# Attention scores in smaller stacks: one copy chain for four heads of a unit instead of eight

## The chip, the cores and the metric

The kernel runs on the 8 cores of one Trainium2 chip. Each core computes one of 8 sequences with the same program and the cores exchange nothing. The metric is the device time of the slowest core, in microseconds.

## The reference

Input x is 8 x 1024 x 256, float32. The output is x plus an attention part of its layer norm, and then plus a mixture of experts of the layer norm of that.

```python
def _forward(x, params):                      # NUM_LEVELS = 3, CHUNK0 = 128, OVERLAP = 64
    chunk = min(CHUNK0, L)
    for level in range(NUM_LEVELS):
        stride = chunk - OVERLAP
        outs = [_mha(cur[:, i:min(i + chunk, L)], *params[level]) for i in range(0, L, stride)]
        cur = jnp.concatenate(outs, axis=1)[:, :L]
        chunk *= 2
# _mha: 8 heads of 32; qkv = x @ Win.T + bin_; softmax(q k^T / sqrt(32)) v; @ Wout.T + bout
# experts: 8 routed (two by sqrt(softplus(logits))) and one shared, each silu(x W1 + b1) W2 + b2
```

Windows have 128, 256 and 512 tokens. What each level has to compute follows from the level above: 7 windows of 128, 4 of 256 and 2 of 512.

## The kernel before, in words

**Tiling.** Each level has two units: windows that together fill up to 512 columns (4 and 3 windows in level 0, 2 and 2 in level 1, 1 and 1 in level 2). The eight heads of a unit are two groups `hg` of four. A group has four *steps* in levels 1 and 2 and in the first unit of level 0, three in the second: a step is a window and 128 of its keys.

**Operations of a unit**, as the plan names them:
- K and Q (L1010 on PE): products of tokens and weights in three passes (high x high, high x low, low x high parts of the numbers). ScalarE writes the high parts to the tile `pack` (L700), VectorE the low ones (L807). V likewise goes to `v_sb` (L705).
- The *stack* (L545, SyncE): twelve DMAs, three pairs of parts by four heads of a group's place, copy `pack` to `stacked`, so that one product over 96 rows gives a score in all three passes. Each DMA carries both head groups, 256 KB. Two stacks exist, one for each unit `u`.
- S (L1061): scores with the queries on the partitions, from the high parts alone in `pack`, on 32 rows of the array. Only their maxima are wanted: VectorE reduces each bank (L815). MT (L1069) transposes the unit's maxima, VectorE negates and splits them (L822, L825), and two DMAs (L552) put them as rows 96 and 97 of the stack's query side.
- ST (L1083): a burst, 512 columns of scores with the keys on the partitions, 98 rows, into one of two PSUM banks; ScalarE takes the exponential (L719) into `probs`. A step has 1, 2 or 4 bursts (level 0, 1, 2).
- PS and PV (L1106): sums of the exponentials, and the weighted values, four heads side by side on 32 columns of the array each. INV (L837 to L841) and NORM (L850, L852, and L641 on GpSimd) divide and split the result into `xt_hi` and `xt_lo`, from which the next level's K starts (it waits for `on_lo`).
- PT, PB, PC (L1134, L1141, L1147) multiply one level's output weights into the next level's input weights. PR, PW1, PWO, PX prepare the experts; PX loads x, rw2 and sw2, 2.1 MB (L586 to L588). OP is the output projection, HOOK a place for experts' tasks.

**Order.** `attention_plan` writes one list, and every engine walks it from start to end (`walk`), doing its share of each item. So each engine is in order, SyncE too: a DMA's place in its queue is the item's place in the plan. `ahead` lists the preparation of a unit (K, Q of both groups, V, all S, one MT); `spaced` deals it out among the bursts of the unit before, between the start and end that `SLOT` gives; `weighted_sums` orders a unit's bursts and puts PS and PV of a step between those of the next. The first burst of a unit waits for the whole stack of the unit (12 x 16 counts of `stack_in`) and its two rows (`rows_in`).

**Banks.** Items other than bursts take turns on two or four banks (`bank_no`), and wait for the last reader of theirs.

## Time and profile before

| | us |
|---|---|
| three runs, median (lowest, highest) | 367.72 (367.4, 368.22) |
| the profiled execution | 367.32 |
| its span, from the first instruction to the last, on the slowest core | 365.5 |
| PE (TensorE matmul) busy | 325.2 (89%) |
| DVE (VectorE) busy | 196.4 (54%) |
| ACT (ScalarE) busy | 126.4 (35%) |
| POOL (GpSimd) busy | 54.0 (15%) |
| mean granted TensorE clock of this core | 0.879 of 2.4 GHz |

All eight cores lie between 359.4 and 365.5 us at a clock of 0.879 to 0.896. PEld is TensorE's weight load, SPq the queue of SyncE. Matmul records overlap, since each lasts until its results are written: the rate is read from start to start.

### The profile page before, as it was taken

The page shows a single profiled execution, that of the slowest core. Times are in us where ns is not written, and L with a number is a line of the kernel's source. Part 1 is how long each engine was busy: PE and PEld are TensorE (multiplying, and loading weights), DVE is VectorE, ACT ScalarE, POOL GpSimd, SP SyncE. Part 2 cuts the span into 40 slices and gives each one's busy share as a digit, 9 for nine tenths or more (in the row PEclk, how much of TensorE's full clock was granted, in tenths as well). Part 3 has the DMA queues.
Part 4 walks back from the last instruction along what each step waited for, and adds up shares of the span by engine and source line. Part 5 has one row for each costly group of instructions (what it writes and reads, how often), then busy time and mean ns, then how long its engine had stood idle before and what let it go on. Part 6 is the DMA issues. An engine that isn't in the chain of part 4 may idle for free.

```text
span 365.5 us, 5402 instructions; the slowest of 8 cores (359.4 to 365.5 us)
## 1 busy us (share of the span) xinstructions
PE 325.2 (89%) x2018; PEld 212.8 (58%) x2018; DVE 196.4 (54%) x447; ACT 126.4 (35%) x234; POOL 54.0 (15%) x65
## 2 busy tenths in 40 slices
PE   7298998999699975699896999989989999999896
PEld 3198676587597541555544643325355487878685
DVE  1462336566512795075862348773474638939270
ACT  1230343331024620232133444444657406334150
POOL 1810001100000001000101000931230222030400
PEclk9787798996659965578586999999999999999999
DMA  6829788019642947149200194000000000000000
GB/s 153 269 47 216 144 176 173 4 35 213 123 111 44 215 93 212 35 93 208 46 2 4 38 213 96 2 4 0 2 1 2 1 2 30 0 31 2 29 0 29
DMA packets 16268, 28.28 MB, mean 77 GB/s; under 512 B 3005, under 2 KB 10867, under 8 KB 16243
## 3 DMA queue, kind: packets, MB, share of 16 engines
q1 hardware_dynamic: 16243, 27.94, 34.1%
q8 instruction: 16, 0.26, 0.3%
q14 instruction: 9, 0.07, 0.1%
HBM read 7.78 MB, written 1.05 MB: 24 GB/s over the span
## 4 chain that ended last, share of the span: by engine, by line
PE 60%; DVE 13%; issue 12%; DMA 5%; SPq 3%; POOL 3%; ACT 3%; POOLq 0%; DVEq 0%; ACTq 0%
PE f L1010 10%; PE a L1010 9%; PE sum L1106 7%; PE o L1106 7%; PE st L1083 5%; DVE mx L815 5%; PE st1b L1083 5%; PE a L1061 3%; PE f L1061 3%; SPq L545 3%; DMA bouts_sb<-bout 2%; DMA stacked<-pack 2%; PE a L1211 2%; PE f L1147 2%; POOL cw L664 2%
## 5 line engine op out<-in xcount | busy, mean ns | idle before, releaser
L719 ACT ACTIVATE probs<-st 128x512 f32<-128x512 f32 (+2 forms) x55 | 32.2, 585 | 67.6 <-PE st L1083 67.3
L815 DVE TENSOR_REDUCE mx<-f 128x1 f32<-128x512 f32 (+3 forms) x58 | 37.1, 674 | 20.4 <-PE a L1061 10.7
L641 POOL TENSOR_TENSOR xt_lo<-o_n,xt_hi 128x512 fp32r<-128x512 f32 (+2 forms) x12 | 14.2, 1179 | 206.5 <-DVE xt_hi L852 206.5
L719 ACT ACTIVATE probs<-st1b 128x512 f32<-128x512 f32 (+2 forms) x55 | 32.1, 583 | 32.8 <-PE st1b L1083 32.8
L815 DVE TENSOR_REDUCE mx<-a 128x1 f32<-128x512 f32 (+3 forms) x54 | 34.9, 673 | 14.0 <-PE a L1061 11.7
L1083 PE MATMUL st<-stacked 98*128 98x256 f32 (+2 forms) x92 | 30.2, 397 | 11.4 <-issue 10.5
L1083 PEld LDWEIGHTS st<-stacked 98*128 98x128 f32 x92 | 16.4, 208 | 33.8 <-issue 18.1
L1106 PE MATMUL o<-probs,v_sb 128*32 128x512 f32 (+4 forms) x368 | 35.1, 457 | 1.0 <-ACT probs L719 1.0
L1106 PE MATMUL sum<-probs,ones 128*32 128x512 f32 (+4 forms) x368 | 35.5, 461 | 0.5 <-ACT probs L719 0.5
L1083 PE MATMUL st1b<-stacked 98*128 98x256 f32 (+2 forms) x92 | 29.0, 385 | 0.0
L1061 PE MATMUL a<-pack 32*128 32x256 f32 (+2 forms) x84 | 26.0, 415 | 3.1 <-DVE mx L815 2.4
L1061 PE MATMUL f<-pack 32*128 32x128 f32 (+2 forms) x100 | 24.4, 396 | 1.1 <-DVE mx L815 0.9
L1083 PEld LDWEIGHTS st1b<-stacked 98*128 98x128 f32 x92 | 16.3, 211 | 10.9 <-issue 9.5
L972 DVE SCALAR_TENSOR_TENSOR late<-late 128x256 f32<-128x256 f32 x36 | 15.1, 420 | 11.3 <-ACT late L765 11.1
L1061 PEld LDWEIGHTS a<-pack 32*128 32x128 f32 x84 | 12.8, 202 | 13.6 <-DVE mx L815 7.1
L664 POOL TENSOR_TENSOR cw<-sp,half 128x16 f32<-128x16 f32 x4 | 11.6, 2900 | 54.7 <-DVE sp L963 54.7
L1061 PEld LDWEIGHTS f<-pack 32*128 32x128 f32 x100 | 12.5, 200 | 11.2 <-issue 5.0
L807 DVE SCALAR_TENSOR_TENSOR pack<-f,bcol,pack 128x512 fp32r<-128x512 f32 x8 | 6.0, 750 | 19.5 <-ACT pack L700 19.5
L1147 PE MATMUL f<-late 128*128 128x512 f32 (+1 forms) x32 | 14.5, 602 | 1.2 <-DVE pack L807 0.7
L1010 PE MATMUL f<-xt_hi,wl_hi 128*128 128x448 f32 (+3 forms) x24 | 10.9, 454 | 4.5 <-DVE xt_lo L799 4.5
L1106 PEld LDWEIGHTS o<-probs,v_sb 128*32 128x32 f32 x368 | 9.4, 117 | 9.3 <-issue 5.4
L807 DVE SCALAR_TENSOR_TENSOR pack<-a,bcol,pack 128x512 fp32r<-128x512 f32 x8 | 6.0, 751 | 14.4 <-ACT pack L700 14.4
(249 smaller groups left out, 641.5 us busy)
## 6 DMA issues: line engine op xcount, KB each, us to landing
stacked<-pack SPq DMA_DIRECT2D x72, 256.0 KB, 6.1
late<-winT SPq DMA_DIRECT2D x3, 768.0 KB, 7.9
late<-rw SPq DMA_DIRECT2D x2, 512.0 KB, 6.0
late<-x SPq DMA_DIRECT2D x1, 1024.0 KB, 8.1
late<-rw SPq DMA_DIRECT2D x1, 1024.0 KB, 10.5
out<-late SPq DMA_DIRECT2D x4, 256.0 KB, 2.2
late<-woutT SPq DMA_DIRECT2D x3, 256.0 KB, 7.4
probs<-x SPq DMA_DIRECT2D x1, 512.0 KB, 6.2
```

The source lines that it names most:

```text
L545: sy.dma_start(stacked[32 * r:32 * r + 32, :, u, g, :, :].bitcast(F32), pack[32 * g:32 * g + 32, kp:qp + 1:qp - kp, :, :]).then_inc(stack_ ...
L641: gp.tensor_tensor(xt_lo[:, hg, u * BANK:u * BANK + cu], o_n[:, 0:cu], xt_hi[:, hg, u * BANK:u * BANK + cu].bitcast(F32), ALU.subtract)\
L664: gp.tensor_tensor(cw[:, 0, :, :], sp[:, 5, :, :], half[:, :, :], ALU.pow).then_inc(cw_c, 1)
L719: ac.activation(dst, src, ACT.Exp, scale=SCALE).then_inc(exp_done, 1)
L807: ve.scalar_tensor_tensor(per_window(pack[:, lo, hg, 0:n], l, u).bitcast(F32R), windows(bk[:, :], l, u), bias, per_window(pack[:, hi, hg, ...
L815: ve.tensor_reduce(mx[:, u, m0:m0 + len(tiles)], bk[:, 0:len(tiles) * levels[l].width].rearrange("p (t k) -> p t k", t=len(tiles)), AX_X, ...
L972: ve.scalar_tensor_tensor(tanh, tanh, 1.0, hs[:, e, :], ALU.add, ALU.mult).then_inc(t1_done, 1)
L1010: last = te.matmul(dst, a(k), c(k), start=(n == 0), stop=(n == 3 * KD - 1))
L1061: last = te.matmul(bk[:, t * lev.width:(t + 1) * lev.width], pack[rows, Q_HI, hg, j * P:(j + 1) * P].bitcast(F32R), pack[rows, K_HI, hg, c ...
L1083: last = te.matmul(st_bank[(k - 1) % 2][:, c * lev.width:(c + 1) * lev.width], kst[u][:, g, hg, c0 + kt * P:c0 + (kt + 1) * P], qst[u][:, ...
L1106: last = te.matmul(dst[32 * g:32 * g + 32, col:col + qv], v_sb[:, u, j, 32 * h:32 * h + 32] if kind == "PV" else ones[:, :], pr[:, g, 0:qv ...
L1147: last = te.matmul(bk[:, 0:cn], wout_st[l - 1][:, k, m * P:(m + 1) * P], win_st[l][:, k, c0:c0 + cn], start=(k == 0), stop=(k == KD - 1))
```

## The change

A stack now belongs to one head group of one unit. With `number` h = 4l + 2u + hg there are twelve; they rotate through three slots (`slot`, h mod 3) and `pack` through two. Each is copied by twelve DMAs of 128 KB right after its own Q, and has its own MT with 16 rows of maxima. Maxima items are called SP: for h in `FROM_PACK` they are computed as before from `pack` on 32 rows; for h = 6, 7, 9, 10, 11 from the stack, on 96 rows, after it has landed. Bursts are numbered otherwise: a cell is one burst bank for each of four heads (ST with g = 0 to 3), up to 512 columns, that is 4, 2 or 1 steps of a group; then come PS and PV of the cell before. The tokens `xt_hi` and `xt_lo` get a second buffer (by level). The plan is written out by hand, cell by cell. All six banks outside `o` and `sum` are dealt out by last use before the first burst and after the last.

```diff
+    def bursts(self, u):
+        steps = self.steps(u)
+        return [steps[b:b + self.per_burst] for b in range(0, len(steps), self.per_burst)]
...
+def maxima_of(levels, l, u, hg):
+    return [("SP", l, u, hg, c, g) for c in range(len(levels[l].chunks(u))) for g in range(4)]
...
+    def cell(k, *between):
+        l, u, hg, n = cells[k]
+        for g in range(4):
+            plan.append(("ST", l, u, hg, n, g))
+            plan.extend(between[g] if g < len(between) else [])
+            if k >= FIRST_OUT and g % 2:
+                plan.append(("HOOK", ROOMS[g // 2]))
+        sums()
+        ends = n == len(levels[l].bursts(u)) - 1
+        owed.extend([("PS", l, u, hg, n)] + ([("INV", l, u, hg)] if ends else []) + [("PV", l, u, hg, n)]
+                    + ([("NORM", l, u, hg)] if ends else []))
+
+    plan += [("T1", 0), ("T1", 1)] + K[0] + Q[0] + K[1] + S[0] + Q[1] + MT[0] + S[1] + fill(("PT", 1)) + V[0, 0]
+    plan += MT[1] + fill(("PB", 1)) + prep[1][:2]
+    cell(0, K[2], Q[2], prep[1][2:3], prep[1][3:])
+    cell(1, S[2], K[3], Q[3], MT[2])
+    cell(2, S[3], V[0, 1][:1], V[0, 1][1:], MT[3])
+    cell(3, fill(("PT", 2)), [], K[4], Q[4])
+    sums()
+    plan += S[4][:4] + K[5] + V[1, 0] + S[4][4:] + Q[5] + MT[4] + fill(("PB", 2)) + prep[2][:2]
+    cell(4, prep[2][2:3], S[5][:4], prep[2][3:], K[6])
+    cell(5, Q[6], S[5][4:], [], MT[5])
+    cell(6, K[7], [], Q[7], S[6][:2])
+    cell(7, S[6][2:4], S[6][4:6], S[6][6:7], S[6][7:] + MT[6])
+    cell(8, V[1, 1][:1], S[7][:2], V[1, 1][1:], S[7][2:4])
+    cell(9, K[8], S[7][4:6], Q[8] + S[7][6:], MT[7])
+    cell(10, K[9], S[8][:4], Q[9], V[2, 0][:1])
+    cell(11, S[8][4:8], [], V[2, 0][1:], S[8][8:12])
+    sums()
+    plan += S[8][12:] + fill(("PR",)) + MT[8] + fill(("PW1",))
+    more = {(8, 1): K[10], (8, 2): Q[10], (9, 0): fill(("PWO",)), (9, 1): K[11], (9, 2): Q[11], (9, 3): V[2, 1][:1],
+            (10, 0): V[2, 1][1:]}
+    for h in range(8, 12):
+        for n in range(4):
+            after = S[h + 1][4 * n:4 * n + 4] if h < 11 else []
+            x = [after[g:g + 1] for g in range(4)]
+            x[1] = x[1] + more.get((h, n), [])
+            if (h, n) == (9, 1):
+                x[3] = x[3] + fill(("PX",))
+            if 4 * h + n - 20 == FIRST_OUT:
+                x[0], x[2] = x[0] + [("OP", 0)], x[2] + [("OP", 2)]
+            if h < 11 and n == 3:
+                x[3] = x[3] + MT[h + 1]
+            cell(4 * h + n - 20, *x)
...
+FIRST_OUT, ROOMS = 21, (1.0, 1.0)
+FROM_PACK = (0, 1, 2, 3, 4, 5, 8)
...
-        pack = sb("pack", [P, 4, 2, BANK])
-        stacked = sb("stacked", [98, 2, 2, 4, 2, BANK], F32R)
+        pack = sb("pack", [P, 2, 4, BANK], F32R)
+        stacked = sb("stacked", [P, 3, 2, 4, BANK], F32R)
...
-                if kind == "Q" and op[3] == 1:
+                if kind == "Q":
+                    h = number(*op[1:])
                     sy.wait_ge(a_dve, a_dve_no[op])
+                    if h >= 3:
+                        sy.wait_ge(st_ready, last_st(h - 3))
                     for r, (kp, qp) in enumerate(STACKED):
                         for g in range(4):
-                            sy.dma_start(stacked[32 * r:32 * r + 32, :, u, g, :, :].bitcast(F32),
-                                         pack[32 * g:32 * g + 32, kp:qp + 1:qp - kp, :, :]).then_inc(stack_in[u], 16)
+                            sy.dma_start(stacked[32 * r:32 * r + 32, slot(h), :, g, :].bitcast(F32),
+                                         pack[32 * g:32 * g + 32, h % 2, kp:qp + 1:qp - kp, :].bitcast(F32))\
+                                .then_inc(stack_in[slot(h)], 16)
...
+                    if h in FROM_PACK:
+                        pe.wait_ge(hi_done, hi_no[("Q", l, u, hg)])
+                    else:
+                        pe.wait_ge(stack_in[slot(h)], STACK * (earlier(h) + 1))
...
+                        if h in FROM_PACK:
+                            rows = slice(32 * g, 32 * g + 32)
+                            last = te.matmul(dst, pack[rows, h % 2, Q_HI, j * P:(j + 1) * P],
+                                             pack[rows, h % 2, K_HI, c0:c0 + lev.width], start=True, stop=True)
+                        else:
+                            last = te.matmul(dst, stacked[0:96, slot(h), 1, g, j * P:(j + 1) * P],
+                                             stacked[0:96, slot(h), 0, g, c0:c0 + lev.width], start=True, stop=True)
...
+                    if (b, g) == (0, 0):
+                        pe.wait_ge(stack_in[slot(h)], STACK * (earlier(h) + 1))
+                        pe.wait_ge(rows_in[slot(h)], 32 * (earlier(h) + 1))
```

## Rows read from the trace of the kernel before

**Rows 1.** By stretch: busy PE, PEld, DVE, ACT, POOL; clock, DMA share, GB/s.

```profile
0.00:49.95 49.95, 38.87 (x190) 29.26 (x190) 18.88 (x38) 12.26 (x19) 10.49 (x23) 0.83 0.69 162
49.95:70.70 20.75, 18.96 (x203) 12.87 (x202) 11.71 (x23) 6.50 (x12) 2.55 (x2) 0.92 0.63 131
70.70:103.70 33.00, 29.36 (x235) 24.96 (x234) 18.33 (x35) 7.40 (x14) 1.72 (x2) 0.78 0.59 125
103.70:149.30 45.60, 36.20 (x246) 22.14 (x246) 23.74 (x41) 15.59 (x26) 2.54 (x2) 0.72 0.53 126
149.30:194.90 45.60, 41.27 (x242) 23.77 (x242) 28.07 (x48) 12.55 (x22) 1.43 (x2) 0.76 0.34 71
194.90:243.20 48.30, 47.91 (x237) 21.57 (x241) 26.21 (x43) 22.31 (x38) 12.67 (x4) 0.93 0.32 66
243.20:291.80 48.60, 44.66 (x287) 22.09 (x279) 27.39 (x90) 26.88 (x54) 10.04 (x12) 1.00 0.01 1
291.80:365.50 73.70, 67.98 (x393) 56.18 (x389) 42.03 (x130) 22.89 (x50) 12.52 (x20) 1.00 0.04 15
```

**Rows 2.** Order of time, PE, level 2: start, us, engine, line, what.

```profile
223.93 0.49 PE L1083 MATMUL st<-stacked 98*128 98x512 f32 x1
224.35 0.50 PE L1061 MATMUL a<-pack 32*128 32x512 f32 x2
224.78 0.50 PE L1083 MATMUL st1b<-stacked 98*128 98x512 f32 x1
225.22 1.06 PE L1106 MATMUL o<-probs,v_sb 128*32 128x512 f32 x8
...
269.45 0.40 PE L1083 MATMUL st<-stacked 98*128 98x512 f32 x1
269.69 0.28 PE L1010 MATMUL a<-x_hi,w_hi 128*128 128x256 f32 x1
```

**Rows 3.** Order of time, the DMA queue of SyncE.

```profile
79.45 11.45 SPq L545 DMA_DIRECT2D stacked<-pack  x12
...
136.40 0.40 SPq L586 DMA_DIRECT2D late<-x  x1
...
141.11 1.42 SPq L552 DMA_DIRECT2D stacked<-nm  x2
```

**Rows 4.** All issues of line 545: duration in ns, least, median, greatest.

```profile
L545 SPq DMA_DIRECT2D stacked<-pack x72: 585/1020/1557, 24.3 to 218.3; - x72
```

**Rows 5.** Busy time by stretch, while one unit's stack is copied.

```profile
79.45:96.00 16.55, 14.02 (x127) 10.97 (x127) 11.89 (x22) 2.78 (x5) 0.86 (x1) 0.79 0.93 192
```

**Rows 6.** Order of time, PE, around the first bursts of two units.

```profile
149.34 0.76 PE L1083 MATMUL st<-stacked 98*128 98x256 f32 x2 [7.02 <-issue]
...
240.82 0.27 PE L1069 MATMUL f<-ident,mx 128*32 128x128 f32 x1
...
244.68 0.47 PE L1083 MATMUL st<-stacked 98*128 98x512 f32 x1 [0.64 <-issue]
```

**Rows 7.** The chain that ended last, pieces of it: start, us, what.

```profile
68.21 2.85 PE f L1147 x8
...
75.45 2.47 PE f L1010 x12
...
98.64 5.25 PE f L1141 x24
...
210.10 1.41 PE f L1010 x12
```

**Rows 8.** Order of time, ACT, DVE and POOL: an exponential, a normalisation's first and last.

```profile
191.85 0.63 DVE L837 STREAM_TRANSPOSE o_n<-sum 128x448 uint32<-128x448 uint32 x1
...
194.60 1.14 POOL L641 TENSOR_TENSOR xt_lo<-o_n,xt_hi 128x448 fp32r<-128x448 f32 x1 [14.76 <-DVE xt_hi L852]
...
224.46 0.60 ACT L719 ACTIVATE probs<-st 128x512 f32<-128x512 f32 x1 [1.24 <-PE st L1083]
```

**Rows 9.** The page's costliest groups: reductions, busy and mean ns of one.

```profile
L815 DVE TENSOR_REDUCE mx<-f 128x1 f32<-128x512 f32 (+3 forms) x58 | 37.1, 674 | 20.4 <-PE a L1061 10.7
```

More of the change, by code:

```diff
@@ L84, in make_levels @@
     return levels[::-1]
-def spaced(chunks, side, start, end):
-    end = min(end, len(chunks))
-    price = [PRICE.get(op[0], 0.5) for op in side]
-    total, out, done, spent = sum(price), [], 0, 0.0
-    for c, some in enumerate(chunks):
-        out.append(list(some))
-        room = total if c >= end - 1 else max(0, c - start + 1) * total / max(1, end - start)
-        while done < len(side) and spent + price[done] / 2 <= room:
-            out[-1].append(side[done])
-            spent += price[done]
-            done += 1
-    return out
@@ L102, in ahead @@
-def ahead(levels, l, u):
-    lev = levels[l]
-    tiles = len(lev.steps(u))
-    values = [("V", l, u, v) for v in range(0, tiles, 2)]
-    out = [(kind, l, u, hg) for hg in range(2) for kind in "KQ"]
-    if u:
-        out, values = out + values, []
-    for hg in range(2):
-        chunks = -(-lev.unit_cols(u) // P // lev.heads_per_item)
-        scores = [("S", l, u, hg, c, g) for c in range(chunks) for g in range(4)]
-        half = len(scores) // 2
-        out += scores[:half] + values[hg:hg + 1] + scores[half:]
-    return out + [("MT", l, u)]
@@ L119, in weighted_sums @@
-def weighted_sums(levels, l, u):
-    lev, out, owed = levels[l], [], []
-    for hg in range(2):
-        steps = lev.steps(u)
-        for j in range(len(steps)):
-            items = [("ST", l, u, hg, j, i) for i in range(lev.items)]
-            half = (len(items) + 1) // 2
-            cut = 2 if len(owed) == 4 else 1
-            for k, it in enumerate(items):
-                out.append((owed[:cut] if k == half else []) + [it])
-            out[-1] += owed[cut:] if len(items) > half else owed
-            owed = [("PS", l, u, hg, j), ("PV", l, u, hg, j)]
-        owed = [owed[0], ("INV", l, u, hg), owed[1], ("NORM", l, u, hg)]
-    return out, owed
@@ L1086, in attn_op @@
+                    wait(pe, exp_done, k - 2)
+                    for s, (w, kt) in enumerate(lev.bursts(u)[b]):
+                        c0, qv, c = w * lev.width, lev.queries(lev.units[u][w]), g % 2 * BANK + s * lev.width
+                        last = te.matmul(st[:, c:c + qv], stacked[0:98, slot(h), 0, g, c0 + kt * P:c0 + (kt + 1) * P],
+                                         stacked[0:98, slot(h), 1, g, c0:c0 + qv], start=True, stop=True)
                     last.then_inc(st_ready, 1)
```

356 lines of the change are left out of this document (172 added, 184 removed).

## The prediction

> **What bounds the kernel now.** I read first the busy times by stretch [rows 1], then TensorE in order of time inside level 2 [rows 2], then the DMA queue of SyncE [rows 3 to 5], then what TensorE waited for at the edges of units [rows 6]. TensorE is busy in nearly every stretch, VectorE in about half, ScalarE less. So TensorE bounds, but in two manners. From 194.9 us on it runs at the high clock and without holes. Before that its mean granted clock is 0.72 to 0.83 in four of five stretches, a mixture of the levels 2.4 and 1.2 GHz, and it has holes: 103.7 to 194.9 is 91 us for level 1, although level 2 has twice the score columns and takes 97 (the stretches are cut at the first burst of each unit). The hole that shows most is 7.02 us ahead of the burst at 149.34 [rows 6]: its rows of maxima were issued at 141.11, behind 2.1 MB issued from 136.40 [rows 3]. A unit's maxima are thus a transfer at the end of SyncE's queue, and what stands ahead of it there counts. With nothing ahead, the transpose of the maxima at 240.82 lets the burst begin at 244.68, 3.86 us later [rows 6].
>
> **What the change does, part by part.** I count in 28 cells (4 in level 0, 8 in level 1, 16 in level 2) and in 12 stacks h (four heads of one unit each; h 0 to 3, 4 to 7, 8 to 11 by level).
>
> *Gain 1, mode switches in level 2.* A score of 512 columns next to a 32-row maximum costs 0.42 to 0.43 from start to start (223.93, 224.35, 224.78, 225.22), next to a full-array product 0.24 (269.45 to 269.69) [rows 2]. PS or PV of a step is about 1.0. A step now is 4 scores + 4 slots of maxima at 0.43 + 2.0 = 5.4. A new cell of h 9 to 11 with its maxima from the stack is 8 x 0.24 + 2.0 + 0.1 = 4.0. But the third score of a cell waits for the first one's exponential: 0.53 to its start (223.93 to 224.46) and 0.60 [rows 2, 8], so 1.2 instead of 0.95 into the cell; the fourth likewise. I take 4.2. Products put between use up this hole. Unit (2,0), 48.3 us today [rows 1], needs 8 x 4.2 + K, Q (4 x 1.42) + V (2 x 1.41 [rows 7]) - 2 for holes that they fill = 40: 8 less.
>
> *Gain 2, level 1.* At the high clock its eight cells need 8 x 4.0 (four scores of 2 x 256 columns 1.1, four maxima 0.9, both sums 2.0), K and Q of h 6 to 9 10.7 (a pair of 448 columns is 2.47 [rows 7]), V 5.6, what remains of the level-2 products 2.6, h 8's maxima 3.5 and small things 2.6: 57 us, against the 91 of today.
>
> *Cover at the start.* The prologue needs only h 0 and 1: after S0 (at 21.8) come Q1, MT0 (waits for VectorE until about 26), S1, PT, V, MT1, PB 5.2 [rows 7] and half of PC at the low clock, 5.2 (twice about 2.6; 2.85 for as much at the high clock [rows 7]). First burst at 42.2 instead of 49.95.
>
> *The price, twelve stacks through one queue.* A unit's 12 copies take the queue 11.45 us (from 79.45) and the DMA engines 16.55 us at 192 GB/s [rows 3, 5]. They become 24 of half the size: the same bytes, 8.2 us for a stack. SyncE walks the plan in order, and in it Q of a later stack stands ahead of MT of the stack whose burst comes next, at h 2 (Q3 before MT2), 4 (Q5 before MT4), 5 (Q6), 6 (Q7), 7 (Q8), 9 (Q10) and 10 (Q11, and PX before that). Behind each MT's DMA nothing moves: TensorE is in order, and the first burst of the stack, then all that follows, waits. The price from Q's last product: 1.53 to the first issue (77.92 to 79.45 [rows 7, 3]), 12 issues at 0.585 or more, 7.0 [rows 4], then the rows, issue 1.2 and landing about 1.7, 2.9 as in the 3.86 above: 11.4. The data give the same: 1.5 + 8.2 + 1.7. The bounds: 3.86 after MT, if the rows were not held up, and 1.5 + 12 x 1.02 (today's median issue [rows 4]) + 2.9 = 16.6, if halving the copies did not shorten an issue. I take 11.4, since the bytes halve and today's issues are held back by full engines.
>
> Even unhindered, MT is the last item of a cell, only the sums (2.0) follow, and 3.86 - 0.2 - 2.0 = 1.7 stay open at each of the eight later edges; MT itself waits 1 us for the last reduction (0.67 [rows 9]).
>
> **The ladder** (Q ends + 11.4 or MT + 3.9, whichever is later; a hole of several us is followed by the low clock, as after 149.34, where the stretch from 149.3 has 0.76 [rows 1]: 0.24 x 2 x 45.6 = 22 us at the low level, 11 lost, over some five places. I add 1.5 to 2.5 each):
> - Cell 0 at 42.2 has K2, Q2, PC. Q3 ends in cell 1 at about 52.9. Cell 2 (h 2): 64.2; TensorE was ready at 55.5, 8.7 idle. Today unit (0,1) starts at 70.7.
> - Cell 3: MT3 at about 71, start 75. Then PT2, K4, Q4, both sums, S4, K5, V, Q5 (ends 92), MT4, PB2 5.2, PC 5.2. Cell 4 at 103.6, with Q5 + 11.4 = 103.4. Today 103.75, but with 4.3 us less left to do (half of PC, S5). So the early start is all given back here.
> - Q6 ends 110.9: cell 6 at 122.3, 5 idle. Q7 ends 127.7; MT6 waits for VectorE, which has a normalisation and six reductions first (to 137): cell 8 at 141. K8 needs the output of h 5: from the end of PS to the end of xt_lo is 3.9 (191.85 to 195.74 [rows 8]), so K8 starts at 153.3, 3 idle. Q8 ends 157.2: cell 10 at 168.6, 6 idle. Cells 10 and 11 with K9, Q9, V, 12 maxima: 187; MT8 after VectorE's normalisation and four reductions at 191.7; cell 12 at 195.7. Today 194.9. So 57 us of work stand in 92: 27 idle, 8 of low clock.
> - Cell 14's Q10 ends 209.5: cell 16 at 220.9, 3.5 idle. PX is issued at about 228.3; its 2.1 MB hold the engines 11 us (136.40 to 149.34 less landing [rows 3, 6]); stack 11 follows, 8.2; MT10's rows land at about 249. TensorE is ready at 242.3. Cell 20 at 249. Today 244.7.
> - The last eight cells: scores 0.94 + sums 2.0 each 23.5, S11 3.8, output projection 2.8, experts' share 14, one edge 3, waits of the experts' chain 3 (5 today: 43.4 of work in 48.6), low clock 2: 52.6. They end at 301.6; today 291.8.
> - The rest is not touched: 73.7 [rows 1].
>
> Sum: 301.6 + 73.7 = 375.3 of span, and 367.32 - 365.5 = 1.8 around it: 377.1. The profiled execution is 0.4 below the median of 367.72. The decimals of the ladder mean nothing; I say **376**.
>
> At the high clock and with no hole the same ladder would end cell 27 at about 228, so 75 us hang on holes and clock, and the range must be wide.
>
> One rule bears on the maxima that stay on 32 rows. In the trace two of them share a slot of 0.43 (224.35, x2 [rows 2]), which is what the sum has. The Trainium skill, TensorE: Matmul & The Clock Gate, Part 3, says that four tiles of 32 rows in different row groups run together, 3.07 times as fast as one after another. The new plan has twelve places where four of them stand side by side on four banks; by the rule each would be 0.43 instead of 0.86 and the sum 5 us less, 371. The trace of before has no such four at the high clock that would decide it.
>
> **Rivals.**
> - *The rows don't wait so long.* If the rows of maxima are hardly held up by the stack ahead, the holes at cells 2, 6, 10, 16, 20 shrink from 8.7 + 5 + 6 + 3.5 + 6.7 = 30 to 1.7 each, 21 less, and with them some 8 of low clock: 347. For: gains 1 and 2 are plain in rows 1 and 2. Against: the 7.02 at 149.34 is such a wait, and 12 issues at 0.585 can't be got round.
> - *Half of it.* The copies issue at 0.4 to 0.5, as the load at 136.40 [rows 3], and the low clock comes back sooner: five holes 2 less, 10 of low clock less: 358. This and the last are the faster side.
> - *Issues do not shrink.* 1.02 each: five more us at cells 2, 6, 10, 16, and some at 4 and 20, 22 in all: 395 or so. Against: the minimum of 0.585 at twice the bytes.
> - *Even.* Holes a third smaller: 366.
> - *The clock stays down though the holes are as forecast.* Small products and 32-row maxima remain in levels 0 and 1: level 1 with 20 us more at the low clock costs 10: 386. For: 130 to 150 and 160 to 185 of before lie in stretches of 0.72 and 0.76. It decides if the clock of level 1 is below 0.8.
> - *The change does not do what it says:* five of twelve stacks give their own maxima, 64 of 112 items, all of level 0 and half of level 1 stay on 32 rows, so levels 0 and 1 gain little by it; that is in the sum.
>
> **How the numbers follow.** My forecast 0.40 (own range 369 to 382), clock down 0.12, issues not shrunk 0.06, even 0.10, half 0.20, rows not held up 0.12. Leaving out the two far ends gives a range of 350 to 389. A difference under 0.2%, 0.7 us, can't be told from none. Slower: 0.40 + 0.12 + 0.06 and a share of even, 0.60; the same 0.04; faster 0.36.
>
> **What would show it.** Each step has its place in the profile after. (1) SyncE's queue: 144 copies of 128 KB, about 0.6 each, and the rows' issue right behind a twelfth copy. (2) TensorE before the first bursts of h 2, 5, 7, 9, 10 idle 3 to 9 us. (3) Cells of level 2 between, 4.0 to 4.4 from PS to PS. (4) Level 1 with TensorE busy clearly below today's 77 of 91, at 0.8 or more of the clock when not just out of a hole. I am wrong if the first burst of h 10 comes before 240, or if that of h 4 comes before 97; and the far side is right if h 8 starts after 203.

## The result: 400.85 us, 8.8% slower

The changed kernel takes 400.85 us (median of 4 runs) against 367.9 of the kernel before on the same chip: ratio 1.0883, 95% interval 1.0857 to 1.0908. I had forecast slower, but 376 with a range that ended at 389. The direction was right and the size was not. Medians in this document are over all executions of a kernel, while ratios and intervals leave out those in the chip's slower state (one of 416.55 us here), and each ratio is to the kernel before as it ran beside that kernel (367.9 to 368.95 us).

The busy time by stretch, cut at the first bursts of h 0, h 2, h 4, h 6, h 8, h 10 and at the last sum (PE, PEld, DVE, ACT, POOL; then clock, DMA share, GB/s; it answers to rows 1):

```profile
0.00:41.64 41.64, 28.32 (x141) 20.77 (x141) 16.14 (x35) 8.67 (x12) 8.76 (x24) 0.84 0.68 171
41.64:66.07 24.43, 12.41 (x142) 10.50 (x142) 8.71 (x17) 7.55 (x14) 1.26 (x1) 0.84 0.69 149
66.07:112.70 46.63, 36.60 (x320) 30.57 (x321) 19.49 (x41) 8.98 (x18) 3.00 (x3) 0.75 0.33 70
112.70:153.80 41.10, 30.53 (x195) 20.38 (x195) 17.41 (x31) 12.42 (x22) 1.27 (x1) 0.75 0.46 106
153.80:210.10 56.30, 35.98 (x306) 27.00 (x303) 29.42 (x49) 14.99 (x25) 3.52 (x3) 0.83 0.27 58
210.10:261.10 51.00, 41.14 (x214) 22.77 (x215) 28.37 (x49) 21.23 (x40) 11.96 (x3) 0.91 0.43 107
261.10:325.30 64.20, 55.37 (x324) 32.43 (x324) 37.79 (x108) 27.07 (x55) 10.52 (x12) 0.89 0.01 2
325.30:399.10 73.80, 68.11 (x393) 56.30 (x389) 42.00 (x130) 22.92 (x50) 12.13 (x20) 1.00 0.04 15
```

Read it against [rows 1]. The first burst comes 8 us earlier than before, and from then on every stage gives something back: h 4 starts at 112.7 (before: 103.7), h 8 at 210.1 (194.9), the last sum is at 325.3 (291.8). In the second line TensorE is busy for half of the stretch. Level 1 (112.7 to 210.1) holds 66.5 us of busy TensorE in 97.4, before 77.5 in 91.2, so that TensorE is not busy for 30.9 us instead of 13.7. The last line is the one that nobody touched: 73.8, before 73.7.

The holes, in order of time on TensorE, at the first bursts of h 2, 4, 5, 7, 8, 9 and 10 and at K of h 5 (start, length, line, idle time and releaser; it answers to rows 6):

```profile
66.07 0.82 PE L1113 MATMUL st<-stacked 98*128 98x128 f32 x3 [12.02 <-issue]
...
90.71 0.74 PE L1023 MATMUL gen<-xt_hi,wl_hi 128*128 128x448 f32 x1 [2.96 <-DVE mx L827]
...
112.71 0.51 PE L1113 MATMUL st<-stacked 98*128 98x256 f32 x2 [3.52 <-issue]
...
134.68 0.76 PE L1113 MATMUL st<-stacked 98*128 98x256 f32 x2 [4.20 <-issue]
...
181.70 0.77 PE L1113 MATMUL st<-stacked 98*128 98x256 f32 x2 [6.93 <-issue]
...
210.12 0.76 PE L1113 MATMUL st<-stacked 98*128 98x512 f32 x1 [3.22 <-DMA stacked<-nm]
...
235.46 0.47 PE L1113 MATMUL st<-stacked 98*128 98x512 f32 x1 [4.95 <-issue]
...
261.12 0.48 PE L1113 MATMUL st<-stacked 98*128 98x512 f32 x1 [2.92 <-issue]
```

And SyncE's queue: the stacks of h 2 and 3 and the rows of h 2, the stacks of h 4 and 5 and the rows of h 4, the stack of h 6 and the rows of h 5 (it answers to rows 3 and 4):

```profile
46.33 17.09 SPq L550 DMA_DIRECT2D stacked<-pack  x24
63.47 1.22 SPq L557 DMA_DIRECT2D stacked<-nm  x2
...
84.72 24.68 SPq L550 DMA_DIRECT2D stacked<-pack  x24
109.45 1.23 SPq L557 DMA_DIRECT2D stacked<-nm  x2
...
124.28 7.75 SPq L550 DMA_DIRECT2D stacked<-pack  x12
132.07 1.23 SPq L557 DMA_DIRECT2D stacked<-nm  x2
```

This is the pattern of the forecast: each pair of rows stands right behind a twelfth or twenty-fourth copy, and the burst follows the rows by 2.6 to 3.3 us (63.47 to 66.07, 109.45 to 112.71, 132.07 to 134.68). A copy of 128 KB holds the queue 0.65 us where nothing but copies stand (7.75 / 12), against 1.02 for twice the bytes [rows 4].

### The profile page after: what moved, and what is told of

It reads as the page before. It is cut to its first block, busy times and chain, and to the rows that moved or that the text cites. A ratio compares the mean times of both kernels' runs of the same rounds, so it can differ in the third digit from the quotient of the medians.

```text
span 399.1 us, 5481 instructions; the slowest of 8 cores (392.3 to 399.1 us)
## 1 busy us (share of the span) xinstructions
PE 308.5 (77%) x2024; PEld 220.7 (55%) x2024; DVE 199.3 (50%) x459; ACT 123.8 (31%) x236; POOL 52.4 (13%) x66
## 4 chain that ended last, share of the span: by engine, by line
PE 53%; issue 23%; DVE 11%; POOL 4%; DMA 3%; SPq 3%; ACT 2%; POOLq 0%; DVEq 0%
PE gen L1023 18%; PE st L1113 7%; PE sum L1133 5%; DVE mx L827 5%; PE o L1133 4%; PE st L1240 3%; PE gen L1176 3%; PE gen L1083 3%; POOL cw L670 2%; DMA bouts_sb<-bout 2%; SPq L550 2%; PE st L1023 2%; PE gen L1170 2%; ACT pack L705 1%; PE gen L1240 1%
## 5 line engine op out<-in xcount | busy, mean ns | idle before, releaser
L727 ACT ACTIVATE probs<-st 128x512 f32<-128x512 f32 (+2 forms) x112 | 61.1, 575 | 120.1 <-PE st L1113 119.4
L827 DVE TENSOR_REDUCE mx<-gen 128x1 f32<-128x512 f32 (+3 forms) x110 | 68.7, 672 | 45.5 <-PE gen L1083 28.4
L1113 PE MATMUL st<-stacked 98*128 98x512 f32 (+3 forms) x184 | 54.8, 375 | 41.8 <-issue 38.1
L1113 PEld LDWEIGHTS st<-stacked 98*128 98x128 f32 x184 | 34.0, 218 | 66.5 <-issue 60.3
L1023 PE MATMUL gen<-xt_hi,wl_hi 128*128 128x448 f32 (+3 forms) x46 | 20.7, 450 | 11.1 <-DVE xt_lo L809 4.7
L1083 PE MATMUL gen<-stacked 96*128 96x512 f32 (+1 forms) x80 | 27.1, 386 | 1.7 <-DVE mx L827 1.7
L1240 PE MATMUL st<-late 128*128 128x256 f32 x108 | 25.4, 385 | 1.1 <-ACT probs L727 1.1
L1240 PEld LDWEIGHTS st<-late 128*128 128x128 f32 x108 | 19.8, 190 | 5.2 <-ACT probs L727 1.5
L705 ACT ACTIVATE pack<-gen,bcol 128x512 fp32r<-128x512 f32 x16 | 11.0, 688 | 32.2 <-PE gen L1023 32.2
L670 POOL TENSOR_TENSOR cw<-sp,half 128x16 f32<-128x16 f32 x4 | 11.6, 2903 | 65.3 <-DVE sp L975 65.3
L1133 PEld LDWEIGHTS o<-probs,v_sb 128*32 128x32 f32 x368 | 11.9, 117 | 14.4 <-issue 10.5
L1023 PE MATMUL gen<-xt_lo,wl_hi 128*128 128x448 f32 (+3 forms) x46 | 19.7, 429 | 0.0
L1023 PE MATMUL gen<-xt_hi,wl_lo 128*128 128x448 f32 (+3 forms) x46 | 19.4, 421 | 0.0
L1023 PE MATMUL gen<-x_hi,w_hi 128*128 128x256 f32 x56 | 18.8, 336 | 0.0
```

The costliest lines, as they stand in the source:

```text
L670: gp.tensor_tensor(cw[:, 0, :, :], sp[:, 5, :, :], half[:, :, :], ALU.pow).then_inc(cw_c, 1)
L705: ac.activation(per_window(dst, l, u), windows(bk[:, :], l, u), ACT.Identity, bias=bias).then_inc(hi_done, 1)
L727: ac.activation(queries(probs[:, (k - 1) % 2, g * BANK:(g + 1) * BANK]), queries(st[:, g % 2 * BANK:(g % 2 + 1) * BANK]), ACT.Exp, scale=S ...
L827: ve.tensor_reduce(mx[:, slot(number(l, u, hg)), t0:t0 + n], bk[:, 0:n * lev.width].rearrange("p (t k) -> p t k", k=lev.width), AX_X, ALU. ...
L1023: last = te.matmul(dst, a(k), c(k), start=(n == 0), stop=(n == 3 * KD - 1))
L1083: last = te.matmul(dst, stacked[0:96, slot(h), 1, g, j * P:(j + 1) * P], stacked[0:96, slot(h), 0, g, c0:c0 + lev.width], start=True, stop ...
```

## The experiments

Fourteen kernels ran. "Kernel 1" is the first of them, and so on. The first four change one thing each in the changed kernel.

**1. The rows of maxima on ScalarE's queue.** Only the two small DMAs of each stack go to another queue.

```diff
-                    for r in range(2):
-                        sy.dma_start(stacked[96 + r:97 + r, slot(h), 1, :, :].bitcast(F32), ...
+                    act.wait_ge(a_dve, a_dve_no[op])
+                    if h >= 3:
+                        act.wait_ge(st_ready, last_st(h - 3))
+                    for r in range(2):
+                        act.dma_start(stacked[96 + r:97 + r, slot(h), 1, :, :].bitcast(F32), ...
```

> Only the queue of the rows of maxima changes: the two rows of each stack are issued by ScalarE instead of SyncE, so they no longer stand behind the next stack's copies; the copies, the plan and TensorE's order stay. My theory (the rows are held up by the stack ahead of them in SyncE's queue): the holes ahead of the first bursts of h 2, 5, 7, 9 and 10 (12.0, 4.2, 6.9, 5.0 and 2.9 us in the changed kernel, 31 in all) shrink to about 1.7 each, 22 less, and up to 5 of low clock go with them: 374 to 380 against the changed kernel's 400.9, a ratio to the kernel before of 1.02 to 1.03. Rival A (the burst waits for its own stack's data, or the DMA engines are full, so that the rows land late from any queue): 397 to 402. Rival B (the clock of levels 0 and 1 stays low whatever the holes are): the holes go but the span falls by under 12: 388 to 395.

Measured: 378.57 us, ratio to the kernel before 1.0267 (1.0215 to 1.0318): 22.3 us faster than the changed kernel. TensorE at the same places (order of time):

```profile
53.98 0.49 PE L1114 MATMUL st<-stacked 98*128 98x128 f32 x3 [3.06 <-issue]
...
113.09 0.47 PE L1114 MATMUL st<-stacked 98*128 98x256 f32 x2 [2.20 <-issue]
...
153.71 0.47 PE L1114 MATMUL st<-stacked 98*128 98x256 f32 x2 [1.81 <-issue]
...
208.76 0.47 PE L1114 MATMUL st<-stacked 98*128 98x512 f32 x1 [2.35 <-issue]
...
236.11 0.47 PE L1114 MATMUL st<-stacked 98*128 98x512 f32 x1 [2.31 <-issue]
```

The holes at h 2, 5, 7, 9 and 10 fell from 31.0 to 11.7, and that at h 4, 3.52 before, is gone. The hole at h 8 stays (3.22, now 3.24). The rows waited for their place in the queue, not for bytes: their landing takes 2.3 us on the new queue (median; 1.9 before the edit), although the next stack is being copied meanwhile, as around the rows of h 2, issued at 50.33 (busy PE to POOL, clock, DMA share, GB/s):

```profile
50.30:54.00 3.70, 0.64 (x25) 0.40 (x17) 2.71 (x6) 0.00 (x0) 0.77 (x1) 1.00 0.96 208
```

Rivals A and B fall.

**2. The same aim by order alone.** The transpose of the maxima stands ahead of the next stack's Q at h 2, 4, 5, 7, 9 and 10; two of the six places are shown.

```diff
-    cell(1, S[2], K[3], Q[3], MT[2])
+    cell(1, S[2], K[3], MT[2], Q[3])
...
-    cell(5, Q[6], S[5][4:], [], MT[5])
+    cell(5, S[5][4:], [], MT[5], Q[6])
```

> Only the order changes: at h 2, 4, 5, 7, 9 and 10 the transpose of the maxima stands ahead of the next stack's Q, so that its rows are issued by SyncE ahead of that stack's copies. The same theory as for the rows on ScalarE's queue, by another edit: holes 20 less, but the transpose now waits for VectorE's last reduction without Q's products as cover (1 us at some of the six places), and the next stack leaves up to 3 us later: 377 to 384. If the stack's own data or the clock is what is late: 397 to 402.

Measured: 397.98 us (1.0779, 1.0708 to 1.0850), only some 3 us faster, where I had expected 17 or more. The holes moved to the other side of the same queue (TensorE's waits for the stacks' copies: us in total, times, longest):

```profile
PE gen L1083 <- DMA stacked<-pack: 24.2, 3, 9.2
```

SyncE waits in order for the rows too, so the next stack leaves late, and the maxima that are taken from stacks of h 6, 10 and 11 now wait for its data. Either order holds up one of the two; a second queue holds up neither.

**3. K of h 5 first**, and Q of h 5 ahead of V and of the last maxima of h 4.

```diff
-    plan += S[4][:4] + K[5] + V[1, 0] + S[4][4:] + Q[5] + MT[4] + ...
+    plan += K[5] + S[4][:4] + Q[5] + V[1, 0] + S[4][4:] + MT[4] + ...
```

> Only the order in the stretch between the bursts of h 3 and h 4 changes: K of h 5 stands ahead of the first four maxima of h 4 instead of behind them, so its bank does not wait for the first of these reductions, which VectorE gets to only behind two normalisations. My theory of the 8 us that this stretch took more than forecast (112.7 instead of 103.6 for the first burst of h 4): the wait of 2.96 at K5 and the low clock behind it are half of it, and Q5 and with it the stack's last copies leave earlier by as much: 3 to 6 us less, 395 to 398. Rival (VectorE's two normalisations and reductions are the path themselves; the wait only moves to the transpose of the maxima or to the next reduction): 400 to 402.

Measured: 395.19 us (1.0709, 1.0647 to 1.0772), 5.7 faster. From h 3's to h 4's first burst it takes 32.1 us (75.05 to 107.15), in the changed kernel 36.4 (76.31 to 112.71). SyncE's copies of h 4 and h 5:

```profile
83.46 18.90 SPq L550 DMA_DIRECT2D stacked<-pack  x24
102.40 1.23 SPq L557 DMA_DIRECT2D stacked<-nm  x2
```

The block of 24 copies lasted 24.68 us in the changed kernel since the second half had to wait for Q of h 5; here 18.90, and the rows behind it are issued at 102.40 instead of 109.45 (1.3 of these 7 us are this run's earlier start of h 3).

**4. Twice as many places for the experts' pieces in the last cells.**

```diff
-            if k >= FIRST_OUT and g % 2:
-                plan.append(("HOOK", ROOMS[g // 2]))
+            if k >= FIRST_OUT:
+                plan.append(("HOOK", 1.0))
```

> Only the number of places changes at which pieces of the experts' chain can be put into the last cells: behind each score group instead of behind every second one, 28 instead of 14. My theory of the last eight cells (64.2 us instead of the 52.6 forecast): the chain of the experts' routing reaches its GpSimd step too late, TensorE waits 1.7 for it and then stands at 0.50 of the clock for some 8 us; with more places it gets there earlier: 3 to 6 us less, 395 to 398. Rival (the places are not what limits, since the output projection starts the chain at the same slot): 399.5 to 402.

Measured: 406.3 us (1.1015, 1.0960 to 1.1070), 5.4 slower: theory and rival both fall. (Routing is the experts' choice of two of eight; VectorE computes the logarithm in it by a series.) VectorE now has steps of the logarithm in between h 11's reductions, and the transpose of h 11's maxima waits 3.12 us for the last of them, where it waited 1.00:

```profile
291.95 0.27 PE L1090 MATMUL gen<-ident,mx 128*16 128x128 f32 x1 [3.12 <-DVE mx L827]
```

**The next four** ask what is left of the 9.8 us by which kernel 1 is slower than the kernel before (378.57 against 368.76 beside it), and test one reading of the kernel before.

**5. Output projection one cell later** (on top of 1):

```diff
-            if 4 * h + n - 20 == FIRST_OUT:
-                x[0], x[2] = x[0] + [("OP", 0)], x[2] + [("OP", 2)]
+            if 4 * h + n - 20 == FIRST_OUT + 1:
+                x[0], x[1] = x[0] + [("OP", 0)], [("OP", 2)] + x[1]
```

The places for the experts' pieces begin one cell later as well.

> On top of the rows issued by ScalarE (378.6 us): the first output projection stands one cell later (first two places of the cell after), where the residual of h 9's output from GpSimd is there, and the experts' pieces begin one cell later too. My theory of the last eight cells (holes of 1 to 3 us, each with about 7 us of low clock behind it, are what they take over the forecast): the hole of 2.92 and about 2 of low clock go: 373.5 to 376.5. Rival (the experts' chain is the path: everything after the projection is one cell, 4 to 5 us, later, and the 12 places that are left are fewer): 378 to 384.

Measured: 377.0 us (1.0229, 1.0151 to 1.0307), between the two ranges, and its interval overlaps that of kernel 1, so that no gain is shown. The hole of 2.92 is gone and a wait of 1.72 for GpSimd's gates has become

```profile
275.71 0.60 PE L1218 MATMUL gen<-ident,cst 128*27 128x128 f32 x2 [4.96 <-POOL cst L671]
```

**6. No maxima from the stacks** (on top of 1):

```diff
-FROM_PACK = (0, 1, 2, 3, 4, 5, 8)
+FROM_PACK = tuple(range(12))
```

> On top of the rows issued by ScalarE (378.6 us): all maxima are taken from the packed 32-row form, none from the stacks. The prediction's gain 1: in level 2 a score and a maximum then cost 0.43 each from start to start instead of 0.24, 8 x 0.19 = 1.5 in each of the twelve cells that carry the maxima of h 9 to 11, and as much in the cells of h 6 and 7: 18 to 24 us more, 396 to 402. Rival (in cells with K, Q and V between them the mode switches vanish in the waits for the exponentials, so gain 1 is small): under 8 us more, 379 to 386.

Measured: 405.08 us (1.0992, 1.0916 to 1.1068), 26.5 slower than kernel 1 and above the range of both theories. The stretch from h 8's to h 10's first burst, and 20 us inside it; then the same stretch in kernel 1:

```profile
184.74:253.56 68.82, 65.51 (x215) 25.64 (x215) 31.86 (x50) 23.14 (x41) 11.87 (x3) 0.70 0.32 80
216.00:236.00 20.00, 19.59 (x62) 7.01 (x54) 10.09 (x18) 5.96 (x12) 8.01 (x3) 0.59 0.36 117
```

```profile
184.78:236.11 51.33, 44.18 (x215) 23.63 (x215) 30.55 (x50) 22.02 (x41) 11.96 (x3) 0.86 0.42 106
```

It takes 68.8 instead of 51.3 of kernel 1, at a mean granted clock of 0.70 instead of 0.86. An estimate from these means: at the full clock the stretches would be 0.70 x 68.8 = 48.2 and 0.86 x 51.3 = 44.1, so that some 4 of the 17.5 us between them are there at an equal clock and some 13 are the clock. Gain 1 was reckoned from slots alone (0.24 instead of 0.43). Taking the maxima from the stacks is worth more than that, and the larger part of it is clock, which gain 1 did not have.

In the 20 us of the second line TensorE is never idle for half a microsecond, and yet the granted clock is 0.59; products of 32 rows, scores and sums stand there in turn. So a hole is not the only thing that goes with the low clock. Such a sequence does not bring it about by itself either: in the kernel before, where the maxima come in part in pairs, 27 us of it ran at 1.00:

```profile
215.80:243.20 27.40, 27.27 (x143) 9.14 (x145) 21.82 (x37) 11.95 (x20) 11.84 (x3) 1.00 0.30 60
```

What makes the difference, the pairs or the 3.25 us hole ahead of h 8's first burst in kernel 6, no run separates.

**7. Four repairs together** (on top of 1): K of h 5 first; the transposes one to three places earlier in their cell, with the maxima 5, 5 and 6 to a cell; both sums ahead of h 8's transpose; the projection a cell later. The core of it:

```diff
-    cell(2, S[3], V[0, 1][:1], V[0, 1][1:], MT[3])
+    cell(2, V[0, 1][:1], MT[3], V[0, 1][1:], [])
...
-    cell(5, Q[6], S[5][4:], [], MT[5])
+    cell(5, [], MT[5], Q[6], [])
...
-            after = S[h + 1][4 * n:4 * n + 4] if h < 11 else []
+            after = S[h + 1][(0, 5, 10, 16)[n]:(5, 10, 16, 16)[n]] if h < 11 else []
...
-                x[3] = x[3] + MT[h + 1]
+                x[0] = MT[h + 1] + x[0]
```

> On top of the rows issued by ScalarE (378.6 us) four things together: K of h 5 ahead of h 4's first maxima (5.7 measured alone on the changed kernel); each transpose of the maxima stands one to three places earlier in its stack's last cell, so that scores and both sums cover the 3.6 us from VectorE's rows to the next stack's first burst (the holes of 3.1, 1.3, 2.2, 1.8, 3.2, 2.4 and 2.3 us); h 8's transpose has both sums ahead of it and the two weight products behind it; the first output projection one cell later (2.9). My theory (what is left against the kernel before is holes at edges, each followed by low clock, and not the cells' own work): 14 us of holes go to 4 and some 6 of low clock with them: 357 to 366, faster than the kernel before. Rival (VectorE's reductions are late at the earlier places, so the transposes wait instead and the burst's scores behind them with it): 370 to 377.

Measured: 380.41 us (1.0352, 1.0271 to 1.0434), no faster than kernel 1. It is 14 us above the range of my theory and 3 above the rival's, and the largest waits are not late reductions: the maxima that moved earlier now wait for the copies of their stack, and the experts' pieces for GpSimd.

```profile
126.17 1.19 PE L1087 MATMUL gen<-stacked 96*128 96x256 f32 x4 [5.02 <-DMA stacked<-pack]
...
185.28 0.76 PE L1117 MATMUL st<-stacked 98*128 98x512 f32 x1 [4.29 <-issue]
...
240.26 1.19 PE L1087 MATMUL gen<-stacked 96*128 96x512 f32 x2 [2.57 <-DMA stacked<-pack]
...
280.46 0.60 PE L1221 MATMUL gen<-ident,cst 128*27 128x128 f32 x2 [4.96 <-POOL cst L674]
```

**8. The kernel before, its rows of maxima on ScalarE's queue**, the same edit as 1.

> The kernel before, with only the queue of its rows of maxima changed: issued by ScalarE instead of SyncE. My theory: the hole of 7.02 us ahead of the burst at 149.34, where the rows stood behind 2.1 MB of another load, shrinks to under 2.5 and 2 to 3 us of low clock behind it go too: 360 to 364. Rival (the engines are full of those 2.1 MB, so that the rows wait there whatever queue they are in): 366.5 to 369.

Measured: 370.6 us (1.0064, 1.0026 to 1.0102), not faster. The theory falls, and the rival's mechanism holds, at a time 1.6 above its range:

```profile
142.28 1.15 ACTq L704 DMA_DIRECT2D stacked<-nm  x2
```

```profile
144.00:146.00 2.00, 0.00 (x0) 0.00 (x0) 1.56 (x3) 0.00 (x0) 0.29 (x1) 0.50 1.08 380
146.00:148.00 2.00, 0.00 (x0) 0.00 (x0) 0.00 (x0) 0.00 (x0) 0.97 (x1) 0.50 1.15 288
```

```profile
149.70 0.77 PE L1082 MATMUL st<-stacked 98*128 98x256 f32 x2 [6.22 <-issue]
```

The first line is the issue of the rows, the next two the stretches behind it, the last the burst. Nothing stood ahead of the rows in their queue, but the 16 engines were full (share 1.08 and 1.15, 380 and 288 GB/s) with the 2.1 MB, and the rows needed 6.8 us to land (the greatest of twelve; the median is 2.7). The trace of the kernel before had it already, in the landing times of its twelve rows (line 552):

```profile
DMA to landing us min/median/max: 2.2/2.2/7.5
```

One of them took 7.5 us, and a wait in the queue would have stood ahead of the issue and not behind it. The Trainium skill, DMA: Bandwidth & Descriptors, section Issuing engines are not separate DMA queues, says that transfers started by different engines run on the same 16 DMA engines and interleave, and that spreading them saves only the time of issuing, usually small beside the transfer. Kernels 1 and 8 agree with the first part from both sides: where time of issuing was the wait, 22.3 us were saved; where bytes were, nothing. That time was not small in the changed kernel: twelve copies hold the queue for 7.75 us, and one of them lands 2.4 us after its issue (median).

**9. Edits 1 and 3 together.**

> The two edits that helped, together: the rows of maxima issued by ScalarE (22.3 faster than the changed kernel) and K of h 5 ahead of h 4's first maxima (5.7 faster). If they act at different places, as I say: 371.5 to 374.5. If both only shorten the way to the first burst of h 4 and the rest is limited elsewhere: 376 to 379.

Measured: 377.65 us (1.0250, 1.0205 to 1.0295). They do not add, as the second of the two expectations had it: kernel 1 alone took 378.57. From h 3's to h 4's first burst kernel 1 takes 32.4, kernel 3 32.1, both together 32.2: each takes away the same 4 us. The late K and Q of h 5 counted because the stack's copies, and with them the rows, left later. Once the rows do not stand behind them, they cost nothing that can be told from noise.

**10. The holes filled.** On top of 9, products that nothing reads, where TensorE idles:

```diff
+                if kind == "WM":
+                    bk = bank_of(op)
+                    free(op)
+                    for _ in range(op[1]):
+                        te.matmul(bk[:, 0:BANK], ident[:, :], spread_tile(ident[:, :], BANK // P), start=True, stop=True)
```

> The same two edits, and TensorE is given products that nothing needs (one or two of 128x512 in a free bank) where it now idles: behind the sums at six edges between stacks, ahead of h 8's first burst, of K of h 8 and of the first output projection. They fill about half of each hole. My theory (each hole of 2 to 3 us is paid twice, in itself and in some 7 us at 0.50 of the clock behind it, 3.3 us each at seven places): with the holes filled the clock stays up: 8 to 18 us less than the same kernel without them, 355 to 365, which would beat the kernel before. Rival (the clock falls for another reason than these holes, or the extra products only delay what follows): the same as without them up to 8 us more, 372 to 382.

Measured: 371.63 us (1.0091, 1.0057 to 1.0124), 6.0 less than without them. The direction is as expected and the size below the 8 to 18 of my theory; it does not beat the kernel before. From h 8's first burst to the last sum the granted clock is 0.92 instead of 0.86.

**11. The kernel before, with the load of 2.1 MB moved.**

```diff
-LATER = {2: (("PR", "PW1", "PWO", "PX"), 8, 13)}
+LATER = {2: (("PR", "PW1", "PWO"), 8, 13), 3: (("PX",), 0, 2)}
```

> The kernel before, with only the load of 2.1 MB moved from the last chunks ahead of the burst at 149.34 to the first chunks behind it. With the rows on another queue that hole stayed at 6.2, and the rows took 6.8 us to land while 288 to 380 GB/s moved. My theory (the engines are full of these bytes, and the rows wait there, not in SyncE's queue): the hole shrinks to about 2, with 2 us of low clock: 361 to 364. Rival (the rows or the stack wait for something else): 366.5 to 369; it could be slower if the load now meets the next stack's copies.

Measured: 363.03 us (0.9857, 0.9814 to 0.9901), 1.4% faster than the kernel before and within the range of my theory. Its queue and its burst:

```profile
141.72 1.20 SPq L552 DMA_DIRECT2D stacked<-nm  x2
143.04 0.52 SPq L586 DMA_DIRECT2D late<-x  x1
```

```profile
144.68 0.47 PE L1083 MATMUL st<-stacked 98*128 98x256 f32 x2 [1.76 <-issue]
```

The hole of 7.02 [rows 6] is 1.76, and the burst begins 3.0 after the rows' issue instead of 8.2. The unit that follows is not disturbed by the load: 42.9 us, before 45.6 [rows 1].

**12. No experts' pieces in the last eight cells** (on the changed kernel; they all stand behind the last burst).

```diff
-            if k >= FIRST_OUT and g % 2:
-                plan.append(("HOOK", ROOMS[g // 2]))
...
-    steps = merged(plan, place_tasks(tasks[:cut], hooks[:-2]) + [tasks[cut:cover], tasks[cover:]])
+    steps = merged(plan, [[t for t in part if t[0] != "GAP"] for part in (tasks[:cover], tasks[cover:])])
```

> The changed kernel with no experts' pieces in its last eight cells: all of them stand behind the last burst. What the cells take without them splits the 64.2 us that were 11.6 over the forecast. By the forecast's own terms they are cells and sums 23.5, h 11's maxima 3.8, output projection 2.8, edge and waits 6: 36 to 38. My theory (their own work was sized rightly, the experts' share and the low clock behind its waits were not): 37 to 42 and a whole of 400 to 412, since the chain is then in the open behind the last burst. Rival (the cells themselves are slower than forecast, whatever stands among them): 45 to 50.

Measured: 421.35 us (1.1430, 1.1376 to 1.1485). The eight cells take 49.4, so the rival holds: the forecast's terms for them without the experts' pieces were too small. Two of h 11's cells, with nothing among them:

```profile
299.20 0.73 PE L1111 MATMUL st<-stacked 98*128 98x512 f32 x2
300.38 0.99 PE L1111 MATMUL st<-stacked 98*128 98x512 f32 x2 [0.45 <-ACT probs L725]
301.31 1.07 PE L1131 MATMUL sum<-probs,ones 128*32 128x512 f32 x8
302.19 1.04 PE L1131 MATMUL o<-probs,v_sb 128*32 128x512 f32 x8
303.16 0.73 PE L1111 MATMUL st<-stacked 98*128 98x512 f32 x2
```

From score to score 3.96 us (299.20 to 303.16), where I had 0.94 + 2.0. These are cells without maxima among them. The whole came out 9 us above my range, since behind the last burst TensorE waits 5.6 for VectorE and 8.1 for GpSimd in the routing chain, for which nothing is left to do meanwhile.

**13. The same with three of its holes filled** (three unneeded products ahead of h 10's first burst, three ahead of the projection, one ahead of h 11's first burst).

> The changed kernel without experts' pieces in its last eight cells (421.4 us; those cells took 49.5 from first burst to last sum), and TensorE is given unneeded products in three of the holes there: three ahead of h 10's first burst, three ahead of the first output projection, one ahead of h 11's first burst. My theory (6 of the 49.5 are low clock behind such holes, and these holes are the reason): the stretch takes 43.5 to 46 and the clock in it is above 0.95 instead of 0.87. Rival (the stretch is slow by the waits for the exponentials and for the residual of h 9, the clock is a by-product): 48.5 to 50.5.

Measured: 414.7 us (1.1263, 1.1190 to 1.1335). The stretch of the eight cells in kernel 12, and then in this one:

```profile
259.50:308.90 49.40, 42.48 (x229) 19.96 (x229) 18.57 (x32) 18.30 (x33) 2.54 (x2) 0.87 0.00 1
```

```profile
259.20:303.10 43.90, 40.46 (x237) 17.64 (x237) 18.26 (x32) 18.00 (x33) 2.54 (x2) 1.00 0.01 2
```

The clock is 1.00 instead of 0.87, and the stretch is 5.5 shorter, although more products are in it. This is the cleanest of the comparisons: idle time in these cells was paid for a second time in low clock, and work that nobody needs takes that second price away. A cell of h 10 with its four maxima of h 11 and nothing else takes 4.19 us here, from its first score to that of the next cell:

```profile
274.45 0.50 PE L1122 MATMUL st<-stacked 98*128 98x512 f32 x1
...
278.64 0.50 PE L1122 MATMUL st<-stacked 98*128 98x512 f32 x1
```

**14. Edit 11 and three unneeded products in the kernel before.**

> The kernel before with the load of 2.1 MB moved behind the burst at 149.34 (363.0 us) and one and two unneeded products of 128x512 in the holes ahead of the first bursts of the third and fourth next units (1.8 and 2.8 us). My theory: low clock of some 6 us behind each hole, 3 us lost at each, goes in part: 358 to 361. Rival (the clock there does not hang on these holes): 362.5 to 365.

Measured: 361.04 us (0.9830, 0.9779 to 0.9881), at the upper edge of what I expected. It is the fastest median of this study, but its interval overlaps that of 11, so that only the gain over the kernel before is shown, and not the step from 11.

## Why the prediction was right or wrong

**The order of events was right.** The queue shows 144 copies, 0.65 to 0.75 us each where the block has no wait in it, with the rows right behind the next stack; TensorE idled at h 2, 5, 7, 9 and 10 for 31.0 us in all, where the ladder had 30; kernel 1 took these holes away by moving nothing but the rows and won 22.3 us, where the first rival had 21 for holes and 8 for clock. Level-2 cells came at 5.3 to 5.6 from sum to sum with K or Q in them, as 4.2 and 1.42 had it. Gain 1 is there, but kernel 6 shows most of its worth to be clock and not slots.

That 31.0 stands so close to 30 is in part luck. At h 2 the hole was 12.0 and not 8.7: loads of parameters held the queue until 46.3, then 24 copies stood there without a break, and the burst came 14.4 us after Q's last product, where the ladder had 11.4. At h 10 it was 2.9 and not 6.7: the copies of h 11's stack (from 250.33, 8.1 us) did not wait for the 2.1 MB issued from 241.37. And one of the signs that I had set for the slow side came: h 8 started after 203, at 210.1.

**The sum was 23.7 us short at the last sum** (325.3 against 301.6). By the ladder's own segments: up to h 3's first burst +1.3, from there to h 4's +7.8, level 1 +5.3, h 8 to h 10 -2.3, the last eight cells +11.6. The step that failed is not the holes but two terms of the ladder for what stands between them, both too small:

- *"Then PT2, K4, Q4, both sums, S4, K5, V, Q5 (ends 92)."* It was summed up as if no item waited for another engine. Four maxima had just taken the four banks, and the first of them is reduced by VectorE only after two normalisations: K of h 5 waited 2.96, Q5 ended near 100, and with it the copies and the rows were late. Kernel 3, which moves K and Q of h 5 forward together, and kernel 1, which takes the rows out from behind the copies, each bring the stretch from 36.4 to 32.1 and 32.4, and kernel 9, with both, to 32.2: some 4 of the 7.8 are the late K and Q by way of SyncE's queue. How much of that is the wait at K and how much Q's place in the plan, no run separates. For the other 3.5 I have only the mean clock of 0.77 in that stretch (0.80 in kernel 9) and no run of its own; they stay open.
- *"The last eight cells: scores 0.94 + sums 2.0 each 23.5."* The terms listed there add up to 52.1, and I wrote 52.6. Kernels 12 and 13 split the 64.2. The experts' pieces and their waits add 14.8 (64.2 less 49.4), where I had 17. Low clock behind holes is 5.5, where I had 2. The remaining 43.9 stand against 33.1 (cells and sums 23.5, S11 3.8, projection 2.8, edge 3), and kernel 13's order of time places the 10.8 between them. The four cells of h 11, which have no maxima, take 3.96 and not 2.94, since their scores wait for the exponentials: 4. I had written this wait down myself (1.2 and more for the scores) and then left it out. The cells of h 10 are near their terms: 4.19 against 2.94 + 0.95. The last pair of sums stands behind the eighth cell and was not counted: 1.9. V of the last unit, 1.4, was forgotten. And the wait ahead of the projection for h 9's residual, 3.3, was not seen (in kernel 13 unneeded products stand in most of it). The 3 for an edge was right.

The split by runs says where time goes when the experts' pieces leave, and not where the low clock stood in the changed kernel. There the mean clock of 0.89 over 64.2 us means some 7 us lost (an estimate: 0.11 x 64.2), most of it from 297.5 to 308.5, behind the wait of 1.72 for GpSimd's gates, which the split counts with the experts.

**Level 1** was 5.3 over in small pieces: waits of transposes for VectorE of 1.3 to 2.2 at h 5, 6 and 7 where I had 1, and 0.75 of the clock up to h 6's first burst. The rival "the clock stays down though the holes are as forecast" named 0.8 as its mark, and the mean over level 1 is just that (0.75 and then 0.83), so it was partly the case; its 386 was still 15 short, as the last cells were not in it.

**The rival "issues do not shrink"** gave 395, nearest to the measured time, and its mechanism did not happen: the issues shrank from 1.02 to 0.65, where the ladder had 0.585. A time that fits is no evidence for the story behind it.

**The reading of the 7.02 us** in the first paragraph, that the rows' place in SyncE's queue made this hole, was wrong, by kernels 8 and 11. The rows were issued behind 2.1 MB, but it was the bytes in the engines and not the queue that held them. The same reading was right for the changed kernel: with the rows on a queue of their own among its 128 KB copies they land in 2.3 us (median), and the burst at 53.98 follows its rows by 3.65 although the engines are busy to 0.96 at 208 GB/s. So the share alone does not tell the two cases apart; what the engines move does. Why large loads hold the rows and these copies do not, no run here shows.

**Four 32-row maxima side by side.** The trace agrees with the rule of the Trainium skill (TensorE: Matmul & The Clock Gate, Part 3) that I had set beside the sum: in the changed kernel four of them with 512 columns take one slot of 0.43, from 192.26 to the next score at 192.69, at a granted clock of 1.00.

```profile
192.26 0.50 PE L1080 MATMUL gen<-pack 32*128 32x512 f32 x4
192.69 0.69 PE L1113 MATMUL st<-stacked 98*128 98x192 f32 x4
```

With slots like this one my sum would have been 371, further from the 400.85; what was missing lay in other terms.

## What to carry to other kernels

Finer units mean more edges: twelve stacks in place of six units doubled the places at which a chain of transpose, VectorE, DMA issue and landing has to be covered. On TensorE such a hole is paid twice where the clock falls behind it, so price a hole with its low clock, and a cell with its slowest wait, before counting what a unit's products cost. Count the items of each stretch against the plan: a pair of sums and half a V were missing from the longest term of this sum. When a small DMA is late, find out whether it stands behind issues (another queue helps) or behind bytes (only moving the bytes helps): kernels 1, 8 and 11 start from the same kind of row, a burst whose wait is put down to "issue", and the landing time of the small transfer on a queue of its own tells which it is.

## What the runs showed of the hardware

- The clock was low without a hole: 20 us at 0.59 with TensorE busy for 19.59 of them, where 32-row maxima alternate with scores and sums (kernel 6). In the kernel before 27 us of such a sequence ran at 1.00. The ladder had tied the low clock to holes.
- Nor is every hole followed by the low clock. In the changed kernel the 2.92 us ahead of 261.12 were followed by 6 us at 1.00, the 2.93 ahead of 270.11 by 2.9 at 0.50, and the 1.72 ahead of 296.58 by 11 at 0.54 (from 297.5).
- A 512-column score next to a 32-row maximum takes 0.72 to 0.73 from start to start at the low clock (186.16, 186.89, 187.61 in kernel 6), against 0.43 at the high one [rows 2].
- Products that nothing reads gave time back: 5.5 us on 49.4 (kernels 12 and 13), 6.0 on a whole run (9 and 10).
- Issues of 128 KB copies hold the queue for 0.65 us, and rows of 8 KB issued on another queue in the midst of them land in 2.3 us; behind a load at 380 GB/s rows of 16 KB needed 6.8 and, on SyncE's queue, 7.5.
